# Bias branch added to the attention scores by VectorE in f32, instead of by TensorE through an identity

**Profiler page.** The page is one execution under the profiler, slowest core; times in us unless marked ns, Lnnn a source line. Parts: engine busy times, 40 slices in busy tenths (PEclk is TensorE's granted clock), DMA queues, the critical chain, the costliest instruction groups (busy, mean ns, idle before and its releaser), DMA issues.

```text
span 1199.7 us, 38530 instructions
## 1 busy us (share of the span) xinstructions
PE 1082.6 (90%) x17100; PEld 789.4 (66%) x17100; DVE 792.8 (66%) x983; ACT 531.7 (44%) x683; POOL 351.5 (29%) x364
## 2 busy tenths in 40 slices
PE   2999999999999999999833689878889999999997
PEld 2989999999999999999831334323334444444443
DVE  6545486675757757476287988689988546465544
ACT  3523735646364563734334967677831211121110
POOL 1374556546565464556410000022300000000000
PEclk9999999999999999999966889999999999999999
DMA  6020020200202010010002445323355654566450
GB/s 211 5 76 4 3 77 3 76 3 3 76 3 76 3 36 8 3 41 3 3 1 50 95 101 131 73 68 74 82 143 150 182 159 115 163 195 189 133 141 36
DMA packets 52116, 89.79 MB, mean 75 GB/s; under 512 B 8795, under 2 KB 36699, under 8 KB 50940
## 3 DMA queue, kind: packets, MB, share of 16 engines
q1 hardware_dynamic: 44264, 80.56, 24.2%
q10 hardware_dynamic: 7700, 6.89, 2.0%
HBM read 36.89 MB, written 11.99 MB: 41 GB/s over the span
## 4 chain that ended last, share of the span: by engine, by line
PE 72%; DVE 17%; ACT 3%; issue 3%; DMA 2%; SPq 2%; POOL 0%; DVEq 0%; ACTq 0%
PE psum L1486 39%; PE psum L1719 15%; PE psum L1733 10%; PE psum L1619 4%; PE psum L1521 2%; DVE small L696 2%; DMA arena<-arena 2%; DVE arena L991 2%; DVE arena L1010 1%; DVE arena L998 1%; PE psum L1534 1%; DVE arena L1004 1%; DVE X L887 1%; DVE small L580 1%; PE psum L1511 1%
## 5 line engine op out<-in xcount | busy, mean ns | idle before, releaser
L1486 PE MATMUL psum<-arena 128*128 128x64 f16 (+2 forms) x11904 | 510.4, 206 | 15.8 <-DMA arena<-arena 12.6
L1486 PEld LDWEIGHTS psum<-arena 128*128 128x128 f16 x11904 | 494.1, 98 | 30.8 <-issue 12.7
L619 DVE TENSOR_TENSOR arena<-psum,arena 128x512 f32<-128x512 f32 x128 | 87.6, 690 | 182.2 <-PE psum L1486 151.4
L1719 PE MATMUL psum<-arena 128*128 128x512 f16 (+2 forms) x936 | 191.1, 365 | 0.0
L1719 PEld LDWEIGHTS psum<-arena 128*128 128x128 f16 x936 | 91.9, 98 | 97.8 <-issue 2.0
L1398 POOL TENSOR_SCALAR arena<-arena,constants_f 128x256 f16<-128x256 f16 x126 | 136.8, 1115 | 0.0
L1394 POOL TENSOR_TENSOR arena<-arena 128x256 f16<-128x256 f32 x63 | 52.7, 836 | 281.0 <-ACT arena L1158 281.0
L1154 ACT ACTIVATE arena<-arena 128x256 f16<-128x256 f32 x63 | 26.4, 418 | 212.8 <-issue 105.5
L1733 PE MATMUL psum<-arena 120*128 120x512 f16 (+1 forms) x528 | 116.8, 379 | 0.7 <-DMA arena<-edge_columns 0.7
L1733 PEld LDWEIGHTS psum<-arena 120*128 120x128 f16 (+1 forms) x528 | 51.3, 97 | 62.9 <-issue 1.1
L1442 POOL TENSOR_TENSOR arena<-arena 128x1024 f32<-128x1024 f32 x16 | 30.4, 1900 | 208.2 <-ACT arena L1298 148.8
(11 more groups left out here) (202 smaller groups left out, 1399.9 us busy)
## 6 DMA issues: line engine op xcount, KB each, us to landing
arena<-in_filter_tables SPq DMA_DIRECT2D x8, 1280.0 KB, 8.9
arena<-arena SPq DMA_DIRECT2D x32, 264.0 KB, 3.9
X<-in_x SPq DMA_DIRECT2D x16, 512.0 KB, 4.8
arena<-arena SPq DMA_DIRECT2D x32, 256.0 KB, 3.9
out<-X SPq DMA_DIRECT2D x16, 512.0 KB, 4.0
arena<-edge_columns SPq DMA_DIRECT2D x90, 80.0 KB
arena<-edge_columns ACTq DMA_DIRECT2D x70, 80.0 KB
arena<-arena SPq DMA_DIRECT2D x32, 140.0 KB, 2.5
```

The source lines that it names most:

```text
L619: v.tensor_tensor(out_, bank_rows(k), biasrow, ALU.add).then_inc([g.staged0, g.staged1][k], 1)
L1486: last = mm(conv[k][:, c0:c1], win[:, kk, lx, y + e, dx:dx + W, :].rearrange("p w s -> p (w s)"), wt[:, lw, d, w0:w1], start=(n == 0), sto ...
L1719: mm(bank[4 * s + 2 * f + hf][:, C * lo:C * hi], tb[:, f, d + 2, lt], xt[s][:, hf, lx, YP + d + lo:YP + d + hi].rearrange("p y c -> p (y c)"),
```

**Old kernel.**

| what | value |
|---|---|
| time, median of 3 runs | 1203.92 us (1201.75 to 1204.23) |
| time of the profiled execution | 1201.51 us |
| its span | 1199.7 us |
| PE busy | 1082.6 us (90%) |
| DVE busy | 792.8 us (66%) |
| ACT busy | 531.7 us (44%) |
| POOL busy | 351.5 us (29%) |
| start of the convolution behind the scores, third and fourth pair | 248.96 and 321.23 us |
| first pair, end of the fourth chunk and start of the sixth | 55.94 and 66.71 us |
| one chunk of convolution (186 matmuls) | 7.84 us |
| end of the last filter, end of the last combination | 1191.35 and 1196.6 us |

**Task.**

```python
q, k, v = conv3x3(x, wq, bq), conv3x3(x, wk, bk), conv3x3(x, wv, bv)
bias = conv7x7(x, wb, bb)
attn = einsum("bchw,bcjw->bchj", q, k) / 16.0 + bias
out  = einsum("bchw,bcjw->bchj", v, softmax(attn, axis=1))   # over channels
```

```python
lstd = sqrt(maximum(avg3x3(x*x) - avg3x3(x)**2, 1e-6))
lstd = (lstd - mn) / (mx - mn + 1e-8)       # mn, mx: extremes over all samples, per channel
x = x + maximum(center_resp - lstd * surround_resp, 0.0)   # two 21x21 filters per sample
```

**Change tried.** The low and high f16 parts are kept for q alone (QQ); the bias branch is copied by ACT to one f32 tile, `added`, and DVE adds it, times 4096, onto the finished scores in PSUM. ACT waits for that sum before it overwrites the tile. For the last pair the sum and the maximum are made bank by bank. The last sample's filters are made left half first, and combined by halves. The extremes of two more samples are made later. In the first pair, the second part of a low-part subtraction is moved behind an evacuation.

```diff
-EARLY = 8
+EARLY = 6
@@ softmax_halves (last pair)
-                v.wait_ge(g.scores_done, j + 1)
+                v.wait_ge(g.b_last, 1)
+                for n in range(4):
+                    v.wait_ge(g.last_scores, n + 1)
+                    link(v.scalar_tensor_tensor(bank[n], added[:, 8 * n:8 * n + 8].rearrange("p c h -> p (c h)"), 4096.0,
+                                                bank[n], ALU.mult, ALU.add))
+                    v.tensor_reduce(mx4[:, n], bank[n].rearrange("p (c h) -> p h c", h=H), AX.X, ALU.max
+                                    ).then_inc(g.max_part, 1)
+                v.wait_ge(g.max_part, 4)
+                link(v.tensor_reduce(mx, mx4.rearrange("p n h -> p h n"), AX.X, ALU.max))
                 for hs in halves:
-                    link(v.tensor_reduce(mx[:, hs], att_hc[:, hs], AX.X, ALU.max))
@@ softmax_a (every other pair)
                 v.wait_ge(g.scores_done, j + 1)
+                link(v.scalar_tensor_tensor(att, added.rearrange("p c h -> p (c h)"), 4096.0, att, ALU.mult, ALU.add),
+                     g.sum_ready)
                 link(v.tensor_reduce(mx, att_hc, AX.X, ALU.max))
@@ DVE, first pair
-            low_a(1, 1)
-            evacuate_rows(0, 4, 5)
+            low_a(1, 1, ((0, 96, 0),))
+            evacuate(0, 4, 0)
+            low_a(1, 1, ((96, P, 1),))
+            evacuate(0, 4, 1)
@@ DVE, last sample
-            combine(NT - 1, 1)
+            combine_half(NT - 1, 1, 0)
+            combine_half(NT - 1, 1, 1)
@@ ACT, highs
-                    a.activation(bq_rows(0, y2), chunk(y2, KB, 2), ACT.Copy)
+                    a.activation(q_rows(0, y2), chunk(y2, KQ), ACT.Copy)
+                    a.activation(b_rows(y2), chunk(y2, KB), ACT.Copy)
@@ ACT, body
                 a.wait_ge(g.scores_done, i)
+                a.wait_ge(g.sum_ready, i)
@@ POOL, lows
-                    gp.tensor_tensor(bq_rows(1, y2), chunk(y2, KB, 2), bq_rows(0, y2), ALU.subtract)
+                    gp.tensor_tensor(q_rows(1, y2), chunk(y2, KQ), q_rows(0, y2), ALU.subtract)
@@ PE, scores
-                    for l in range(2):
-                        mm(bank[c8], ident16, BQ[l][:, 8 * c8:8 * c8 + 8].rearrange("p c h -> p (c h)"), start=(l == 0),
-                           stop=False, skip_group_check=True)
@@ PE, filters of the last sample
+                if last_sample:
+                    rest_of(0, 0)
+                    rest_of(1, 0).then_inc(g.filtered, 1)
+                    rows_of(0, 1)
+                    rows_of(1, 1)
+                    rest_of(0, 1)
+                    last = rest_of(1, 1)
@@ DVE, new function
+            def combine_half(t, s, hf):
+                n = 2 * t + s
+                un = ut[:, hf].rearrange("p y c -> p (y c)")
+                at_ = 2048 * s + 512 * hf
+                v.wait_ge(g.filtered, n + 1 + hf)
+                link(v.scalar_tensor_tensor(un, psum[:, at_ + 1024:at_ + 1536], 1.0 / (XS * TS), un, ALU.mult, ALU.mult))
+                link(v.scalar_tensor_tensor(un, psum[:, at_:at_ + 512], 1.0 / (XS * TS), un, ALU.mult, ALU.subtract))
+                link(v.transpose(back[:, hf], ut[:, hf]))
+                xb = X[:, n - t + 7 * s, :, NH * hf:NH * hf + NH]
+                v.scalar_tensor_tensor(xb, back[:, hf], 0.0, xb, ALU.max, ALU.add).then_inc(g.last_half, 1)
```

More of the change, by code:

```diff
@@ L151, in program @@
         chs = sbuf("constants_f16", 3 * P, F16)
-        ident16 = chs[:, 0:P]
         near, over = chs[:, P:2 * P], chs[:, 2 * P:3 * P]
@@ L184, in program @@
         weights_end = at[0]
-        BQ = [take(2 * C * H, F16, "p (m h) -> p m h", h=H) for _ in range(2)]
+        added = take(C * H, F32, "p (m h) -> p m h", h=H)
+        QQ = [take(C * H, F16, "p (m h) -> p m h", h=H) for _ in range(2)]
         kx_at = at[0]
@@ L292, in program @@
         mx, sm = tiny(H), tiny(H)
+        mx4 = stage[:, 0].rearrange("p m z -> p (m z)")[:, 0:4 * H].rearrange("p (n h) -> p n h", n=4)
         psum = ctx.enter_context(nc.psum_tensor("psum", [P, 8 * 512], F32))
@@ L301, in program @@
             "consts_in halves_in bn_in bn_out passed klow hi_ready lo_ready w1_max w1_spread raw_in raw1_in x_in "
-            "windows_zero weights_ready first_hi first_lo first_b kh_last bqh_last kx_last lo_last "
+            "windows_zero weights_ready first_hi first_lo first_b kh_last qh_last b_last kx_last lo_last "
             "mv_ready stat_done var_ready sd_ready ab_ready ahi_ready alo_ready b_copied "
-            "scores_done shifted_ready exp_done prob_ready ph_ready shifted_half exp_half prob_half ph_half "
+            "scores_done last_scores sum_ready max_part shifted_ready exp_done prob_ready ph_ready shifted_half exp_half prob_half ph_half "
             "pl_ready pv_done o_ready "
@@ L313, in program @@
             "tab_0 tab_1 yn_ready yn_turned xh xl edge_out0 edge_out1 outer_in0 outer_in1 edge_in0 edge_in1 right_in0 right_in1 "
-            "padsB_0 padsB_1 clamped sd3 filtered ps_free out_ready outs ").split()}
+            "padsB_0 padsB_1 clamped sd3 last_half filtered ps_free out_ready outs ").split()}
         for k in range(2):
@@ L332, in v_rows, with b_rows, q_rows @@
             return VV[l][:, bass.ds((i % 2) * C, C), 8 * y2:8 * y2 + 8]
-        def bq_rows(l, y2):
-            return BQ[l][:, :, 8 * y2:8 * y2 + 8]
+        def b_rows(y2):
+            return added[:, :, 8 * y2:8 * y2 + 8]
+        def q_rows(l, y2):
+            return QQ[l][:, :, 8 * y2:8 * y2 + 8]
         def k_rows(l, y2, s):
@@ L549, in _ @@
                 store_out(NT - 2, s)
-            for s in range(2):
-                store_out(NT - 1, s)
+            store_out(NT - 1, 0)
+            sp.wait_ge(g.last_half, 2)
+            sp.dma_start(out[:, B - 1], X[:, B - 1].rearrange("p y w -> p (y w)")).then_inc(g.outs, 16)
             sp.wait_ge(g.outs, 16 * B)
@@ L705, in last_lows @@
                     v.tensor_scalar(k_rows(1, y2, s), last[:, 1], smask[s], None, ALU.mult).then_inc(g.lo_last, 1)
-                v.wait_ge(g.bqh_last, 1)
-                v.tensor_tensor(bq_rows(1, y2), chunk(y2, KB, 2), bq_rows(0, y2), ALU.subtract).then_inc(g.lo_last, 1)
+                v.wait_ge(g.qh_last, 1)
+                v.tensor_tensor(q_rows(1, y2), chunk(y2, KQ), q_rows(0, y2), ALU.subtract).then_inc(g.lo_last, 1)
             def quantise_weights():
@@ L792, in _ @@
             with v.Fori(1, NPAIR - 2) as i:
-                link.loop(i - 1, 20)
+                link.loop(i - 1, 21)
                 body(i, True, True)
@@ L1214, in _ @@
             a.activation(khl[:, y2 % 2, 0], chunk(y2, KK), ACT.Copy).then_inc(g.kh_last, 1)
-            a.activation(bq_rows(0, y2), chunk(y2, KB, 2), ACT.Copy).then_inc(g.bqh_last, 1)
+            a.activation(q_rows(0, y2), chunk(y2, KQ), ACT.Copy).then_inc(g.qh_last, 1)
             for s in range(2):
@@ L1219, in _ @@
             a.activation(v_rows(0, NPAIR - 1, y2), chunk(y2, KV), ACT.Copy).then_inc(g.hi_ready, 1)
+            a.activation(b_rows(y2), chunk(y2, KB), ACT.Copy).then_inc(g.b_last, 1)
             halves = (slice(0, H // 2), slice(H // 2, H))
@@ L1505, in scores @@
                 for c8 in range(4):
-                    for l in range(2):
-                        mm(bank[c8], ident16, BQ[l][:, 8 * c8:8 * c8 + 8].rearrange("p c h -> p (c h)"), start=(l == 0),
-                           stop=False, skip_group_check=True)
                     for c in range(8 * c8, 8 * c8 + 8):
                         for lk, lq in ((0, 0), (0, 1), (1, 0)):
-                            last = mm(att[:, H * c:H * c + H], KX[lk][:, c].rearrange("p h s -> p (h s)"), BQ[lq][:, C + c],
-                                      start=False, stop=(c % 8 == 7 and lk == 1), skip_group_check=True)
-                last.then_inc(g.scores_done, 1)
+                            last = mm(att[:, H * c:H * c + H], KX[lk][:, c].rearrange("p h s -> p (h s)"), QQ[lq][:, c],
+                                      start=(c % 8 == 0 and lk + lq == 0), stop=(c % 8 == 7 and lk == 1),
+                                      skip_group_check=True)
+                    if isinstance(j, int) and j == NPAIR - 1:
+                        last.then_inc(g.last_scores, 1)
+                if not (isinstance(j, int) and j == NPAIR - 1):
+                    last.then_inc(g.scores_done, 1)
             def attend(j, kk):
@@ L1711, in filters, with rows_of, rest_of @@
                 tb = tab[slot]
+                def rows_of(f, hf):
+                    for d in (0, -1, 1, -2, 2):
+                        if not filled[t, f, d + 2]:
+                            continue
+                        lo, hi = max(0, -d), NY - max(0, d)
+                        for lt, lx in ((0, 0), (0, 1), (1, 0)):
+                            mm(bank[4 * s + 2 * f + hf][:, C * lo:C * hi], tb[:, f, d + 2, lt],
+                               xt[s][:, hf, lx, YP + d + lo:YP + d + hi].rearrange("p y c -> p (y c)"),
```

(20 more changed lines are left out.)

**Predicted.** TensorE was taken as nearly always busy in attention, waiting once per pair for DVE. Terms -3.4 + 1.2 - 2.9 - 0.6 - 2.4 - 2.4 = -10.5 gave 1193.4 us, range 1188 to 1199.

**Outcome.** Run time went down by 0.61%.

| | before | after |
|---|---|---|
| time, median of 6 runs | 1202.17 us (1200.67 to 1204.23) | 1193.99 us (1192.12 to 1200.27) |
| profiled execution, its span | 1201.51, 1199.7 us | 1200.27, 1197.3 us |
| PE, DVE, ACT, POOL busy | 1082.6, 792.8, 531.7, 351.5 us | 1076.6, 808.9, 537.1, 321.8 us |

The ratio is 0.9939 (0.992 to 0.9959), so 7.3 us faster (4.9 to 9.6), or 0.6%.

A forecast was written before the change was run, and what follows sets the result against it.

The forecast's parts named there:

- the subtraction in the first pair: First pair: put behind the evacuation, DVE's subtraction holds nobody up, and TensorE regains its lost time: -2.9 us.
- two samples' extremes: Stage of variances: moving two samples' extremes later could give 4.8 us, but ACT leaves about 1.2 each: -2.4 us.
- the last combination by halves: End of the kernel: four operations of about 1.24 us become four of half the size: -2.4 us.
- the removed matmuls give nothing in five pairs: Second to sixth pair's scores: taking out eight identity matmuls, 1.7 us per pair, only lengthens TensorE's idling.
- 1.7 us each where DVE is not late: First scores and those with no normalisation behind: the removed matmuls pay, 2 x 1.7 = 3.4 us saved.
- the stall by the later softmax: Five pairs: DVE's added sum, about 2.3 us, delays an evacuation, 0.2 to 0.3 us of stall each: +1.2 us.
- The rival: Attention: later softmax also shifts the following evacuations, each of seven pairs loses 2 us: 1206.5 us; slower given 0.02.
- the last pair's softmax by banks, -0.6 us: Last pair: softmax by banks starts sooner but has more instructions, -0.6 us.

The follow-up runs named there:

- the bias part alone: Kernel before with only the bias sum moved to DVE and the last pair's softmax by banks: 1203.62 us, ratio 1.0025.
- the rest alone: Kernel before with only the first pair's subtraction behind the evacuation, two samples' extremes later and last filters by halves: 1192.77 us, ratio 0.9929.

**Why the predicted time came out, and which steps did not.**

The predicted 1193.4 us lies close to the measured 1193.99, and part of that is luck. The prediction took 10.5 us off 1203.92, the median of three runs; the median of six was 1202.17, and the gain was 7.3 us (4.9 to 9.6), so the forecast gain was too large and the starting value too high. The two halves of the sum did not come out alike either. The prediction gave -2.8 us to the bias part (-3.4 + 1.2 - 0.6) and -7.7 us to the rest (-2.9 - 2.4 - 2.4). With the bias part alone the kernel took 1203.62 us, 3.0 us more than before (1.2 to 4.9); with the rest alone it took 1192.77 us, 8.5 us less (6.5 to 10.5). The main cause of the gain is thus the three rearrangements: the subtraction in the first pair moved off POOL's way, two samples' extremes moved out of the stage that DVE sets, and the last combination by halves. The three were run together only; the share of each, below, is read from the traces. Moving the bias branch from TensorE to DVE cost time.

**Right: the removed matmuls give nothing in five pairs.** The prediction said that TensorE there waits for an evacuation that DVE reaches only behind statistics and normalisation, so that 1.7 us less of scores become 1.7 us more of waiting. The wait grew from 0.26 to 2.08 us (from nothing to 1.65 in the sixth pair), and the convolution behind it began no sooner. The cause is shown by leaving out the minimum of five pairs, 2.3 us of DVE each ahead of that evacuation: the changed kernel gained 10.7 us by it (1183.34 us), the kernel before 1.8 us (1199.09).

**Right in one place, too large in the other: 1.7 us each where DVE is not late.** The first scores gave it, 2.80 us instead of 4.53 (104.55 less 100.02). The seventh pair gave 1.2: from the sixth convolution behind the scores to the seventh it is 70.53 us instead of 71.74.

**Nearly right: the stall by the later softmax.** Foreseen was 1.2 us in five pairs. Where the clock stayed up, a pair took 72.69 us instead of 72.27; over the five distances this comes to about 1.6 us. The rival, by which the following evacuations shift as well and each of seven pairs loses 2 us, did not occur (its terms add up to 1206.2 us and not to the 1206.5 given).

**Missed: what a longer wait does to the clock.** The prediction put the longer wait at nothing. In the three traces with such waits, the granted clock was at 0.50 (1.2 GHz) for about 3 us behind 7 of the 12 of 2.06 to 2.11 us, and behind none of the three of about 1.65; with a fall a pair took 74.0 us, 1.3 more than without. With the wait filled by matmuls the clock stayed at 1.00 behind all five, as it did at the same place in the kernel before, where TensorE waited 0.3 us at most. In the changed kernel's trace three falls make 3.9 us, and in the trace of the bias part alone two make 2.6. This is one reason why the profiled execution, at 1200.27 us, was slow; the stages between attention and variances, which the diff leaves alone, took 1.4 us more in it as well. How much of the median the falls cost was not resolved: filled, the kernel took 1193.45 us. But with the bias part alone, the four of ten executions with a mean granted clock of 0.968 took 1200.85 to 1201.44 us, no more than the kernel before (1201.63), and the three at 0.958 and 0.959 took 1206.85 to 1207.63: what makes the bias part slower in the median goes with the clock. Where in the kernel it fell in the slow ones is not known, as only one of the ten has a trace.

**The step that failed: the last pair's softmax by banks, -0.6 us.** The prediction gave no working for this term. The softmax was to start sooner than the one of before, bank by bank behind TensorE. But DVE was still at the statistics of the pair before, and came to the first bank only at 603.17 us, 0.02 us after the last of the four was done. Then four sums, four maxima and a maximum of maxima took 6.06 us to the first subtraction, and the part from the last evacuation to the first sum of exponentials took 14.88 us instead of 13.46: +1.4 instead of -0.6. With one sum and the maxima by halves it took 13.69 us, so the pieces alone cost 1.2 of it.

One gain of the bias part was not in the prediction: POOL's subtraction in the first pair is made for q alone, on half the elements (0.66 us instead of 1.16 where nothing holds it up), and with the bias part alone TensorE waited 2.13 us there instead of 2.62, 0.5 less. Put together, -1.7 - 1.2 + 1.6 + 1.4 - 0.5 and two falls (2.6) are +2.2 us for the bias part, inside the measured 1.2 to 4.9. The number of falls is that of one trace, and its execution was the fastest of the ten (1200.85 us); the untouched stages between attention and variances took 2.3 us less in it than before, and 135.0 to 139.9 us over the eight traces.

**Right in size: the rest.** In the first pair TensorE waited 2.62 us for the evacuation before, 0.30 with the rest alone and not at all in the changed kernel; the prediction had 2.9. (Its 3.51 us for DVE's subtraction is the mean of five later pairs; in the first pair it took about 3.0. The sum did not use it.) In the trace of before the clock fell behind that wait too, so that three chunks took 25.27 us instead of 23.65; with the bias part alone it did not, behind 2.13 us. POOL's operations stand while DVE subtracts: in the kernel before, POOL's subtraction took 3.49 us beside DVE's, 1.16 elsewhere. "SBUF — State Buffer" of the Trainium skill (section "SBUF: two separate sides") describes one pair of ports shared by these two engines, held as an exclusive lock for a whole instruction; the trace's 3.49 us agree. The extremes gave 2.7 us (130.29 instead of 133.00), predicted 2.4 from ACT's work as the next limit. The end gave 2.3 us (2.88 instead of 5.14), predicted 2.4. With 2.3 for the first pair, these are 7.3 us, and 8.9 with the fall of the clock that went with the long wait; the measured 8.5 lies between.

**What to carry to other kernels.**

Before work is taken from the busiest engine, look at each place for what releases it: here 1.7 us less of matmuls became 1.7 to 1.8 us more of waiting in five places out of eight, and work put on the engine that was already late cost more than it saved (3.0 us slower with that part alone). A stage by pieces pays only if the consumer is free when the first piece is ready; look at what stands ahead of it in its own order. Once TensorE waits for DVE, the lever is DVE's chain: the same 2.3 us cut was worth 1.8 us over five pairs before the change and 10.7 after it.

**What the runs showed of the hardware.**

Between stretches of more than 60 us in which TensorE hardly pauses, a wait of 2.06 to 2.11 us was followed by about 3 us at a granted clock of 0.50 in 7 of 12 cases, each costing 1.3 us of the pair; the three waits of 1.65 or 1.66 us, in the sixth pair, were not. Waits of up to 0.3 us at the same place were not either, in five pairs each of the kernel before and of the rest alone. The longer waits elsewhere were: 2.62 us in the first pair of the kernel before (a granted clock of 0.59 from 66.8 to 70 us), and 2.81 to 3.08 us ahead of the last scores in all eight traces, where in the changed kernel 96 matmuls take 4.36 us that take 2.80 at full clock. Which of the equal waits of 2.1 us is followed by the fall is not told by anything seen in these traces.
